# Gelu of the experts written back into its PSUM bank, other buffers for the gated products, routing in four slots

**Profile.** One profiled execution on the slowest core, in us unless ns is written; L12 is line 12 of the kernel. 1 busy time (PEld: TensorE's weight loads), 2 busy tenths in 40 slices (PEclk: granted clock), 3 DMA queues, 4 the chain that ended last, 5 costly groups with the idle time before them and its releaser, 6 DMA issues.

```text
span 1900.0 us, 35527 instructions
## 1 busy us (share of the span) xinstructions
PE 1767.2 (93%) x10789; PEld 1286.9 (68%) x10789; DVE 1525.8 (80%) x3377; ACT 1345.0 (71%) x3865; POOL 919.5 (48%) x1544
## 2 busy tenths in 40 slices
PE   3999999999999986999997899999999999988998
PEld 2778888888888775887775666666666566655554
DVE  5788888888888865566756999999999998986765
ACT  1567776776767753444444999999999999986666
POOL 1122232232232210032236899999998999983200
PEclk9999999999999988999996999999999999999999
DMA  3311111111111100000000000000000000004555
GB/s 96 99 40 44 34 37 48 34 36 46 38 34 46 31 1 1 1 1 1 1 1 1 2 2 2 2 2 2 2 2 2 2 2 2 2 2 182 190 199 190
DMA packets 30520, 69.05 MB, mean 36 GB/s; under 512 B 14108, under 2 KB 14748, under 8 KB 28028
## 3 DMA queue, kind: packets, MB, share of 16 engines
q1 hardware_dynamic: 30332, 66.78, 10.7%
HBM read 45.12 MB, written 2.36 MB: 25 GB/s over the span
## 4 chain that ended last, share of the span: by engine, by line
PE 25%; POOL 17%; issue 9%; DVE 7%; ACT 2%; DVEq 0%; POOLq 0%; ACTq 0%
POOL apb L1575 5%; PE ps L65 4%; PE ps L67 3%; PE ps L66 3%; PE ps L1793 3%; POOL atq L1561 3%; POOL aqr L1561 2%; POOL atq L1568 2%; POOL aqr L1568 2%; PE ps L1779 2%; PE ps L1780 1%; PE ps L1201 1%; PE ps L1218 1%; PE ps L1189 1%; PE ps L1228 1%
## 5 line engine op out<-in xcount | busy, mean ns | idle before, releaser
L1461 ACT ACTIVATE apb<-ps,amx 128x128 f32<-128x128 f32 x1024 | 362.4, 378 | 11.1 <-DVE amx L1321 8.8
L1575 POOL TENSOR_TENSOR apb<-apb,arc 128x512 f32<-128x512 f32 x256 | 266.7, 1047 | 56.3 <-DVE arc L1329 56.0
L1461 ACT ACTIVATION_READ_ACCUMULATOR apb<-ps,amx 128x1 f32 x1024 | 224.0, 219 | 0.0
L1201 PEld LDWEIGHTS ps<-const,apb 128*128 128x128 f32 x1024 | 109.6, 141 | 153.5 <-DVE apT L1336 85.4
L583 POOL TENSOR_TENSOR h0h<-h0h,const 128x1 fp32r<-128x1 f32 x256 | 46.7, 217 | 338.0 <-DVE h0l L479 338.0
L65 PE MATMUL ps<-h0h,w123h 128*128 128x512 f32 x512 | 203.6, 398 | 0.0
L66 PE MATMUL ps<-h0l,w123h 128*128 128x512 f32 x512 | 203.1, 397 | 0.0
L67 PE MATMUL ps<-h0h,w123l 128*128 128x512 f32 x512 | 202.8, 396 | 0.0
L1336 DVE COPY apT<-ps 128x512 f32<-128x512 f32 x256 | 171.2, 669 | 35.2 <-PE ps L1201 34.5
L1201 PE MATMUL ps<-const,apb 128*128 128x128 f32 x1024 | 166.1, 285 | 34.9 <-DVE apT L1336 28.7
L479 DVE SCALAR_TENSOR_TENSOR h0l<-ps,h0h 128x1024 fp32r<-128x1024 f32 x128 | 156.1, 1219 | 46.4 <-ACT h0h L383 46.4
(11 more groups left out here) (329 smaller groups left out, 5045.6 us busy)
## 6 DMA issues: line engine op xcount, KB each, us to landing
h<-gates SPq DMA_DIRECT2D x8, 2048.0 KB, 7.0
atq<-gates SPq DMA_DIRECT2D x8, 2048.0 KB, 7.1
x0k<-x0h SPq DMA_DIRECT2D x128, 72.0 KB
x<-in_x SPq DMA_DIRECT2D x32, 192.0 KB, 2.6
x0k<-x0l SPq DMA_DIRECT2D x64, 72.0 KB
x0k<-x0h SPq DMA_DIRECT2D x64, 48.0 KB
out<-akT SPq DMA_DIRECT2D x16, 128.0 KB, 1.9
x0k<-x0l SPq DMA_DIRECT2D x32, 48.0 KB
```

What stands on the lines that cost most here:

```text
L1201: last = pe.transpose(ps[:, TB, h * T:(h + 1) * T], pb[:, i % 2, 4 * k + h, :], K["ident"])
L1461: last = ac.activation(pb[:, i % 2, head, :], ps[:, SB[n % 3], h * T:(h + 1) * T], ACT.Exp, bias=mx[:, k, h:h + 1], accum_out=sm[:, i % 2, ...
L1575: po.tensor_tensor(p, p, rc[:, i % 2, 4 * k:4 * k + 4].unsqueeze(2).to_broadcast([T, 4, T]), ALU.mult).then_inc(S["pn"], 1)
```

**Starting point.**

| what | us |
|---|---|
| median of three runs | 1900.52 (1900.4 to 1902.37) |
| the profiled execution | 1901.92, span 1900.0 |
| TensorE busy over the span | 1767.2 (93%) |
| VectorE busy | 1525.8 (80%) |
| ScalarE busy | 1345.0 (71%) |
| GpSimd busy | 919.5 (48%) |

**Computes.**

```
xn = layernorm(layernorm(h)) * gamma + beta        # h: 64 x 128 x 64
logits = xn @ Wr + br                              # 8 experts
top_vals, top_idx = top_k(logits, 2)
w_full = one-hot sum of softmax(top_vals)          # two gates of eight are not zero
for e in range(8):
    hid = gelu(xn @ W1[e] + b1[e])                 # 64 -> 128
    y += (hid @ W2[e] + b2[e]) * w_full[..., e]    # 128 -> 64
out = h + y
```

**Change tried.**

`hg` is gone: Gelu is written back into the bank that it reads, and the product reads it from there. The up product of four experts later therefore waits for the product (`mult`), no longer for `gelu`, and Gelu's own waits for `mult` and for the attention's `pt` go. The gated products of experts 4 to 7 leave `pT` for the second half of the query buffer, the key buffer and two slots of the value buffer (experts 0 to 3 stay in `qT`), so product 4 waits for other semaphores of the attention. The routing of groups 1 to 3 takes four slots instead of six, that of group 1 beginning a slot earlier. TensorE's gate transposes of quads 2 to 15 stand one slot earlier, and ScalarE's copies of them stay in their slots. The logits of quads 6 and 7 move forward two slots.

```diff
-    hg = att["pb"][:, 0, 0:16, :].rearrange("p (e r) t -> p e (r t)", e=4)
-    hws = (att["qT"][:].rearrange("p b (c r) t -> p (b c) (r t)", r=4),
-           att["pT"][:].rearrange("p (e r) t -> p e (r t)", e=4))
+    hws = tuple(att["qT"][:].rearrange("p b (c r) t -> p (b c) (r t)", r=4)[:, n, :] for n in range(4)) + (
+        att["qr1"][:, 0, :], att["qr1"][:, 1, :], att["kn"][:].rearrange("p r a d -> p (r a d)"),
+        att["vs"][:, 1:3, :, :].rearrange("p n r d -> p (n r d)"))
...
     def hw(e):
-        return hws[e // 4][:, e % 4, :]
+        return hws[e]
...
-    at_logits = {PARTS - 14: (0, 1), PARTS - 13: (2, 3), U0 + 3: (4, 5), U0 + 5: (6, 7)}
+    at_logits = {PARTS - 14: (0, 1), PARTS - 13: (2, 3), U0 + 3: (4, 5, 6, 7)}
...
-    at_gates.update({U0 + 4 * q - 5: q for q in range(2, QUADS)})
+    at_gates.update({U0 + 4 * q - 6: q for q in range(2, QUADS)})
     gating = {PARTS - 12 + n: (0, (n,)) for n in range(7)}
-    gating.update({U0 + 16 * (g - 1) + 5 + n: (g, (n,) if n < 5 else (5, 6)) for g in range(1, GROUPS) for n in range(6)})
+    gating.update({U0 + 16 * (g - 1) + (4 if g == 1 else 5) + n: (g, parts) for g in range(1, GROUPS)
+                   for n, parts in enumerate(((0, 1), (2, 3), (4,), (5, 6)))})
...
-    at_keep_gates = {kept_at(u): q for u, q in at_gates.items()}
+    at_keep_gates = {u + 1: q for u, q in at_gates.items()}
...
             if i >= 4:
-                pe.wait_ge(S["gelu"], i - 3)
+                pe.wait_ge(S["mult"], i - 3)
...
             ac.wait_ge(S["up"], i + 1)
-            if i == 0:
-                ac.wait_ge(before["pt"], PARTS - 4)
-            if i >= 4:
-                ac.wait_ge(S["mult"], i - 3)
-            ac.activation(hg[:, e % 4, :], ps[:, U[i % 4], :], ACT.Gelu, bias=b1p[:, e:e + 1]
+            ac.activation(ps[:, U[i % 4], :], ps[:, U[i % 4], :], ACT.Gelu, bias=b1p[:, e:e + 1]
                           ).then_inc(S["gelu"], 1)
...
             if i == 4:
-                ve.wait_ge(before["pv"], HALVES)
+                ve.wait_ge(before["qt"], HALVES)
+                ve.wait_ge(before["kt"], QUADS)
+                ve.wait_ge(before["pv"], 8 * (QUADS - 1))
...
-            ve.tensor_tensor(hw(e), gb[q % 2][:, e, :], hg[:, e % 4, :], ALU.mult).then_inc(S["mult"], 1)
+            ve.tensor_tensor(hw(e), gb[q % 2][:, e, :], ps[:, U[i % 4], :], ALU.mult).then_inc(S["mult"], 1)
```

More of the change, by code:

```diff
@@ L1601, in attention_phase @@
     return dict(tensor=tensor, vector=vector, scalar=scalar, gpsimd=gpsimd, S=S, first=first(0) - 6, xc=xc, xf=xf, pb=pb,
-                xx=xx, wh=wh, tq=tq, qT=qT, kT=kT, ks=ks, pT=pT)
+                xx=xx, wh=wh, tq=tq, qT=qT, kT=kT, ks=ks, qr1=qr[1], kn=kn, vs=vs)
 def ffn_phase(nc, V, out, sem, ctx, att, kept):
```

**Effect.** The edit saved 0.75% of the run time.

| | before | after |
|---|---|---|
| median, us | 1900.46 | 1887.59 |
| span of the profiled execution, us | 1900.0 | 1886.4 |
| ratio, 95% interval | | 0.9925 [0.9907, 0.9942] |

The kernel is 0.75% faster, 12.9 us by the medians. The two traced executions differ by 1900.0 - 1886.4 = 13.6 us. Nearly all of that lies in the slots of the experts: from the first up product to the end of the span it took 1900.0 - 1719.90 = 180.1 us before and 1886.4 - 1719.18 = 167.2 us after, also 12.9 us less.

The account below looks back on a forecast made before the run. The prediction took TensorE as the limit in the last 190 us. Removing 6.3 us of idle time and 5 of 6.8 us of clock loss made about 11 us: 1900.5 - 11 = 1889.5 us, range 1885.5 to 1896.5.

Parts of the forecast that it names:

- TensorE's three waits for a routing, 4.7 us, go: Gate transposes behind the three later routings: routing ends about 4 us earlier, transposes about 2 us, so 4.7 us of waits vanish.
- Gate transposes ahead of the logits' products hide 1.6 of the 2.6 us: Output transposes waiting for ScalarE's copy of the gates: gates ahead of the logits hide some 1.6 of 2.6 us.
- 5 of 6.8 us of clock come back: 20 us windows with a stop, granted clock 0.83, 0.91, 0.92: of 6.8 us lost there, 5 counted as gain.
- VectorE's early freedom at the start of the experts is worth nothing: Start of the experts: VectorE is free earlier, but this gains nothing because TensorE is busy there.
- The ring of four PSUM banks holds: Up banks, now freed by the product: up, Gelu, product take about 0.4 + 0.6 + 0.6 us, well inside 4.5 us.
- VectorE's fuller routing slots are absorbed: Routing slots: VectorE gets about 2 us more work, absorbed by its idle time ahead of the products and the ring's spare time.
- The strongest way to slower: Experts: Gelu in PSUM so long the four-bank ring sets the pace, 1.0 us per half quad, 1921 us; slower 0.05.

**Why the prediction was right.**

**The main cause.** TensorE is the limit among the experts: busy 20.00 of 20 us in the windows without a stop. Its queue, which holds the program's order, stood at the gate transposes (of the matrix that a routing makes) until VectorE had finished that routing: 4.7 us in three waits, with a lower granted clock at each (0.83, 0.91 and 0.92 over 20 us, which makes another 6.8 us in the traced execution). The new slots finish each routing before it is wanted. With the slot tables alone the kernel took 1890.21 us against 1899.59; with only the wait taken away and all work left, 1891.86 us; with the change complete but the routing begun two or three slots later, 1900.79 us, and the gain was gone. With Gelu and the products in PSUM alone it took 1896.89 us, so that part is worth about 0.2%, the slots about 0.6%, and 0.75% was measured for both.

**The sum, term by term.** The prediction was 1889.5 us, 11 us less than before, in the range 1885.5 to 1896.5; the measured time is 1887.59 us, 12.9 us less. The mechanism was right; single terms missed by up to 1.8 us, and not all to the same side.

- *TensorE's three waits for a routing, 4.7 us, go:* right, with some luck. The prediction had each routing end 4 us earlier and the transposes come 2 us earlier, a margin of 2 us; the longest wait, 2.21 us, would have kept 0.2 us by that. Counted from the start of the down products ahead of the transposes, the matrix of the third of the four routings was ready 1805.12 - 1801.34 = 3.78 us behind it before and is ready 1793.57 - 1793.35 = 0.22 us ahead of it now: 4.0 us earlier, as foreseen. But the transposes came forward by 0.6 us and not 2, since TensorE had only the logits' products between (0.61 us). So the margin was 3.4 us, and the routing that was 2.21 us late is now done 1.25 us before TensorE reaches its transposes.
- *Gate transposes ahead of the logits' products hide 1.6 of the 2.6 us in which the output transposes wait for ScalarE's copies of the gates:* too much; 1.1 us went and 1.5 stayed. The logits' products between take only some 0.5 us, and ScalarE's two copies of about 0.6 us each still end last.
- *5 of 6.8 us of clock come back:* mis-sized on the safe side. In the profiled run all 6.8 went: the windows that stood at 0.83, 0.91 and 0.92 stand at 1.00.
- *VectorE's early freedom at the start of the experts is worth nothing:* right for the 5.9 us that VectorE's products of Gelu and gates of experts 4 to 7 waited for the attention's last reader of their old buffer; TensorE had work through all of it. But a gain stands just ahead of it that the prediction had no term for. The first four products took 4.07 us before and 2.48 us after, so the last copies of the attention's weights behind them in VectorE's queue came sooner, and TensorE's transposes that wait for these started 1726.58 - 1719.90 = 6.68 us after the first up product before, 1724.39 - 1719.18 = 5.21 us after it now: 1.5 us. With the new slots but the old Gelu the four products still took 4.07 us; with the new Gelu and the old slots, 2.48 us.
- *The ring of four PSUM banks holds, although VectorE's product of Gelu and gates now frees a bank and not Gelu, and VectorE's fuller routing slots are absorbed:* right. From 1730 to 1870 us TensorE never stands idle at an up product for VectorE's product, though the room is less: the weight loads of up products wait for it nine times there (5.6 us) while earlier matmuls still run. The one stop of TensorE, 0.56 us, is in the last quad, where the product itself stood for its gates' DMA. This was not foreseen: the spread of that quad's gates takes 8.92 us, and the products now come up against it.

From the two traces: 4.7 + 1.1 + 6.8 + 1.5 - 0.6 = 13.5 us, against 12.9 us by which the experts' stretch became shorter. The starts of the up products say where, by half quads (the up products of four experts on 512 tokens; there are 32): counted from the first, the changed kernel is 2.1 us ahead at the sixth half quad (1751.46 us for 1754.23) and wins 4.9, 3.2 and 3.8 us over the three stretches in which a routing ends (up to 1762.24 us for 1769.87, from 1791.32 to 1801.01 us for 1799.09 to 1811.96, and from 1828.88 to 1837.76 us for 1839.91 to 1852.63). Between these it wins 0.2 us, and behind them it gives back 1.3 us, 0.6 of it in the last quad.

VectorE's first four products (DVE, x4), a subtraction of GpSimd (POOL) and the transposes that TensorE (PE) makes behind them, before and then in the changed kernel:

```profile
...
1721.11 0.62 POOL L2068 TENSOR_TENSOR axc<-h,mv 128x256 f32<-128x256 f32 x1
...
1721.86 4.07 DVE L1997 TENSOR_TENSOR aqT<-h,apb 128x512 f32<-128x512 f32 x4 [0.98 <-ACT apb L1857]
...
1724.32 1.06 POOL L2068 TENSOR_TENSOR axc<-h,mv 128x256 f32<-128x256 f32 x1
...
1726.58 0.66 PE L1201 MATMUL ps<-const,apb 128*128 128x128 f32 x4 [1.41 <-DVE apT L1336]
...
```

```profile
...
1721.11 2.48 DVE L1996 TENSOR_TENSOR aqT<-h,ps 128x512 f32<-128x512 f32 x4 [0.96 <-ACT ps L1854]
...
1722.93 0.62 POOL L2067 TENSOR_TENSOR axc<-h,mv 128x256 f32<-128x256 f32 x1
...
1724.39 0.66 PE L1201 MATMUL ps<-const,apb 128*128 128x128 f32 x4
...
```

GpSimd is busy in both stretches. One of these products took 878 to 1212 ns before, with both inputs in SBUF, where the medians among the experts are 685 to 691 ns; with one input in PSUM it takes 677 to 690 ns everywhere. GpSimd's subtraction of 256 columns took 0.62 us just ahead of the products and 1.06 us beside them before, and 0.62 us beside them after. The Trainium skill, "SBUF — State Buffer", section "Who interferes with whom", says that a VectorE instruction with two SBUF inputs contends with a GpSimd instruction that reads SBUF, and one with at most one SBUF input, outside the 2-port performance modes, doesn't. The traces agree, with these numbers. Before, nine more products from 1778 to 1789 us, where GpSimd is busy again, took 878 to 1224 ns; that cost nothing, since the up products there start at the same distances in both kernels, within 0.1 us.

**The strongest way to slower** was a Gelu that takes longer in place and lets the ring set the pace. It takes less: 666 ns in the mean against 692 ns. With Gelu and the products in PSUM alone it was 666 ns too, and with the slot tables alone 692 ns. The Trainium skill, "ScalarE: Activation LUTs", section "Step-by-step: what each stage is for", says that ScalarE writes to PSUM faster than to SBUF; the 26 ns agree.

**What to carry to other kernels.**

Look for an instruction of the limiting engine that stands in its queue for a result which another engine could have had earlier, and move the producer first: here the new slots alone were worth 0.6%, with no instruction removed. Price such a wait by the slower stretch after it as well as by its own length, but treat the clock part as uncertain. Count how far an instruction moves by the work that stands between its old and its new place, not by slots: one slot was 0.6 us here. And where VectorE and GpSimd work side by side, an operand left in PSUM can shorten VectorE's instructions without any change of their work (four products in 2.48 us for 4.07).

**What the runs showed of the hardware.**

A stop of TensorE is not always followed by a fall of its clock. In the kernel before, after waits of 1.44 and 2.21 us, the granted clock was 0.57 from 1806 to 1810 us and 0.58 from 1847 to 1851 us, and it was 0.50, the lower of its two levels (1.2 of 2.4 GHz), from 1762 to 1768 us, at and after the second of two waits of 1.04 and 1.30 us. With the old slots but Gelu and the products in PSUM, the wait of 1.39 us at the same transposes as the 1.44 us was followed by 1.00. And the stop of 1.41 us before the attention's transposes, which ended at 1726.58 us with 1.00 behind it in the kernel before, ended at 1728.07 us with 0.50 behind it (1728.4 to 1731.7 us) with the slot tables alone. In the changed kernel with its routing begun two or three slots later, a wait of 2.51 us ended at 1803.38 us and the clock stayed at 1.00 through the window, while it fell during the wait of 3.10 us that ended at 1844.10 us (0.94 from 1839 to 1844 us) and was 0.50 from 1844 to 1850 us:

```profile
...
1803.38 0.63 PE L1763 MATMUL ps<-const,wpool 128*128 128x128 f32 x4 [2.51 <-DVE wpool L60]
1803.77 0.59 PE L1752 MATMUL ps<-fwr,w123l 128*128 128x16 f32 x4
1804.21 0.66 PE L1802 MATMUL ps<-const,mw 128*128 128x128 f32 x4
1804.62 0.48 PE L1780 MATMUL ps<-w123l,w0s 128*128 128x512 f32 x1
1804.94 0.40 PE L1781 MATMUL ps<-w123l,fw1l 128*128 128x512 f32 x1
...
```

```profile
...
1844.10 1.09 PE L1763 MATMUL ps<-const,wpool 128*128 128x128 f32 x4 [3.10 <-DVE wpool L60]
1844.98 1.06 PE L1802 MATMUL ps<-const,mw 128*128 128x128 f32 x4
1845.69 0.78 PE L1780 MATMUL ps<-w123h,w0s 128*128 128x512 f32 x1
1846.27 0.63 PE L1781 MATMUL ps<-w123h,fw1l 128*128 128x512 f32 x1
...
```

Up products of the same shape take 0.40 us in the one and 0.63 us in the other. What decides between the two was not tested; the clock's share of the gain, up to 6.8 us in the traces, is therefore the part that can come out otherwise from one execution to the next.
